# AdaLN transformer block: the first product of two scale column sums moved from VectorE to ScalarE, and q's first product behind a column

### What is the reference?

```python
mod = (silu(c) @ wmod).reshape(B, 6, 1, -1)          # c: (8, 512), wmod: (512, 3072)
sa, ca, ga, sb, cb, gb = (mod[:, i] for i in range(6))
ga, gb = guarded(ga), guarded(gb)                    # sign * max(|g|, 0.25)
h = layernorm(x) * (1 + ca) + sa                     # x: (8, 512, 512)
x = x + ga * attention(h)                            # 16 heads of 128, w_qkv (512, 6144), w_o (2048, 512)
h = layernorm(x) * (1 + cb) + sb
x = x + gb * ffn(h)                                  # dequantised int32 weights, hidden 1408
```

### Which lines change?

ScalarE multiplies the first block of the scale columns of chunks 2 and 3 by its c, behind its copy of chunk 0 and of chunk 1, and writes the product to a buffer of its own. VectorE's first operation on these two columns is then the second product, with ScalarE's as the addend, in place of a first product by itself; chunk 1's modulation stays behind the first operation on chunk 2. On TensorE, the scale column of chunk 2 is put ahead of q's first product.

```diff
+ACT_FIRST = (2, 3)
...
+        first_products = {k: v_sum[:, n * P:(n + 1) * P] for n, k in enumerate(ACT_FIRST)}
...
+        def colparts_before(k):
+
+            return sum(KT - (c in ACT_FIRST) for c in DVE_COLS if c < k)
...
+            def col_first(k):
+
+                act.wait_ge(d_cols[k], 16)
+                act.activation(first_products[k], cols_in[:, k, 0, SCALE1, :], ACT.Copy,
+                               scale=cS[:, 0:1]).then_inc(s_colfirst, 1)
...
                 act.activation(hT_hl[:, HI, k, :], ps[k][:, :], ACT.Copy).then_inc(s_hhi, 1)
+                if k < len(ACT_FIRST):
+                    col_first(ACT_FIRST[k])
...
-                dve.tensor_scalar(total, cols(0), cS[:, 0:1], None, ALU.mult).then_inc(s_colpart, 1)
+                if k in ACT_FIRST:
+                    dve.wait_ge(s_colfirst, ACT_FIRST.index(k) + 1)
+                    dve.scalar_tensor_tensor(total, cols(1), cS[:, 1:2], first_products[k],
+                                             ALU.mult, ALU.add).then_inc(s_colpart, 1)
+                else:
+                    dve.tensor_scalar(total, cols(0), cS[:, 0:1], None, ALU.mult).then_inc(s_colpart, 1)
                 if between:
                     between()
-                for j in range(1, KT):
-                    dve.wait_ge(s_colpart, KT * n + j)
+                for j in range(2 if k in ACT_FIRST else 1, KT):
+                    dve.wait_ge(s_colpart, colparts_before(k) + (j - 1 if k in ACT_FIRST else j))
...
-                    pe.wait_ge(s_colpart, KT * (DVE_COLS.index(k) + 1))
+                    pe.wait_ge(s_colpart, colparts_before(k + 1))
...
             modulation_col(1, SCALE1)
             modulation_col(2, SHIFT)
+            modulation_col(2, SCALE1)
             pe.wait_ge(s_w0hi, 1)
             project_first_q([0], [], True, False, (HI,))
-            modulation_col(2, SCALE1)
             modulation_col(3, SHIFT)
```

More of the change, by code:

```diff
@@ L168, in adaln_block @@
                                                     sem("s_halves"))
-        s_colpart, s_cols, s_mod1 = sem("s_colpart"), sem("s_cols"), sem("s_mod1")
+        s_colpart, s_colfirst, s_cols, s_mod1 = sem("s_colpart"), sem("s_colfirst"), sem("s_cols"), sem("s_mod1")
         s_part, s_parthi, s_partlo, s_row, s_guard, s_rowdone = (sem("s_part"), sem("s_parthi"), sem("s_partlo"),
```

### Where does the old version spend its time?

The page is one execution under the profiler, slowest core; times in us unless marked ns, Lnnn a source line. Parts: engine busy times, 40 slices in busy tenths (PEclk is TensorE's granted clock), DMA queues, the critical chain, the costliest instruction groups (busy, mean ns, idle before and its releaser), DMA issues.

```text
span 309.3 us, 4240 instructions; the slowest of 8 cores (307.7 to 309.3 us)
## 1 busy us (share of the span) xinstructions
PE 302.1 (98%) x1442; PEld 253.6 (82%) x1442; DVE 225.9 (73%) x406; ACT 186.8 (60%) x357; POOL 127.7 (41%) x112
## 2 busy tenths in 40 slices
PE   7899999999999999999999999999999999999994
PEld 7788888888888888888878888888887999888883
DVE  2888888878788877969888867759787958333335
ACT  5468468767768686765586695855782437353210
POOL 1153845889564555637275645553610210000000
PEclk9999999999999999999999999999999999999999
DMA  7992992266542961555243341300410009500003
GB/s 184 299 327 66 243 259 90 62 210 186 183 150 70 284 220 67 176 210 192 80 155 110 132 162 46 136 0 0 141 64 0 3 0 291 220 1 2 0 0 140
DMA packets 12727, 39.90 MB, mean 129 GB/s; under 512 B 1824, under 2 KB 2080, under 8 KB 12192
## 3 DMA queue, kind: packets, MB, share of 16 engines
q1 hardware_dynamic: 12272, 39.21, 40.9%
q10 hardware_dynamic: 432, 0.40, 0.4%
HBM read 38.55 MB, written 1.05 MB: 128 GB/s over the span
## 4 chain that ended last, share of the span: by engine, by line
PE 77%; issue 18%; DMA 2%; DVE 1%; ACT 1%; POOL 0%; POOLq 0%; SPq 0%
PE bank L1023 71%; DMA res<-x 2%; PE bank L1039 1%; PE bank L1154 1%; PE bank L1101 1%; PE bank L1250 1%; PE bank L1163 0%; ACT hF L549 0%; PE bank L1150 0%; PE bank L1104 0%; PE bank L1129 0%; POOL hT_hl L412 0%; ACT prob L586 0%; PE bank L1134 0%; POOLq L80 0%
## 5 line engine op out<-in xcount | busy, mean ns | idle before, releaser
L1023 PE MATMUL bank<-hT_hl,w_hl 128*128 128x512 f32 (+1 forms) x676 | 153.1, 382 | 0.0
L1023 PEld LDWEIGHTS bank<-hT_hl,w_hl 128*128 128x128 f32 x676 | 123.4, 188 | 24.8 <-issue 0.4
L380 POOL TENSOR_TENSOR w_hl<-wqkv_raw,w_hl 128x512 fp32r<-128x512 f32 x48 | 61.7, 1298 | 32.4 <-ACT w_hl L471 28.7
L1023 PE MATMUL bank<-wo_hl,v_hl 128*128 128x512 f32 x208 | 50.5, 390 | 0.0
L502 ACT ACTIVATE bank<-bank,neg_max 128x512 f32<-128x512 f32 x62 | 40.7, 657 | 11.4 <-DVE neg_max L716 11.4
L1023 PE MATMUL bank<-k_hl,q_hl 128*128 128x512 f32 x192 | 46.1, 389 | 0.0
L1023 PEld LDWEIGHTS bank<-wo_hl,v_hl 128*128 128x128 f32 x208 | 38.9, 188 | 8.0
L716 DVE TENSOR_REDUCE neg_max<-bank 128x1 f32<-128x512 f32 x64 | 42.0, 687 | 0.8 <-PE bank L1023 0.7
L1023 PEld LDWEIGHTS bank<-k_hl,q_hl 128*128 128x128 f32 x192 | 36.0, 188 | 7.5
L401 POOL TENSOR_TENSOR wo_hl<-wo_raw,wo_hl 128x512 fp32r<-128x512 f32 x16 | 20.6, 1296 | 30.2 <-ACT wo_hl L485 30.2
L406 POOL TENSOR_TENSOR v_hl<-v_sum,v_hl 128x512 fp32r<-128x512 f32 x15 | 19.4, 1296 | 25.1 <-ACT v_hl L532 24.9
(11 more groups left out here) (140 smaller groups left out, 388.3 us busy)
## 6 DMA issues: line engine op xcount, KB each, us to landing
w_int<-wffn SPq DMA_DIRECT2D x15, 768.0 KB, 5.8
wqkv_raw<-wqkv SPq DMA_DIRECT2D x15, 512.0 KB, 5.6
wqkv_raw<-wqkv SPq DMA_DIRECT2D x18, 256.0 KB, 3.5
wo_raw<-wo SPq DMA_DIRECT2D x16, 256.0 KB, 3.5
wqkv_raw<-wffn SPq DMA_DIRECT2D x3, 768.0 KB, 5.3
w_int<-wmod_cols SPq DMA_DIRECT2D x4, 512.0 KB, 9.7
hF<-wmod_rows SPq DMA_DIRECT2D x4, 512.0 KB, 9.2
res<-x SPq DMA_DIRECT2D x4, 256.0 KB, 5.4
```

The lines of the kernel that those rows point to most:

```text
L380: return pool.tensor_tensor(w_hl[:, h % 2, LO, cols], wqkv_raw[:, h % 2, a, :, :].rearrange("p k n -> p (k n)"), as_f32(w_hl[:, h % 2, HI, ...
L1023: ins = pe.matmul(out_, lhsT_hl(left), rhs_hl(right), start=start and n == 0, stop=stop and n == len(passes) - 1)
```

### How long did it take before?

| what | value |
|---|---|
| time, median of 3 | 311.25 us (310.88 to 311.53) |
| profiled execution, its time | 311.19 us |
| span of its slowest core (core 1) | 309.3 us |
| spans of all cores | 307.7 to 309.3 us |
| granted TensorE clock | 0.998 to 1.000 |
| TensorE busy | 302.1 us, 98% |
| VectorE busy | 225.9 us, 73% |
| ScalarE busy | 186.8 us, 60% |
| GpSimd busy | 127.7 us, 41% |
| chain that ended last | TensorE 77%, issue 18%, DMA 2%, VectorE 1%, ScalarE 1% |
| ScalarE copies 128x512 to k_hl, mean | 599 ns |
| ScalarE copies 128x1024 to w_hl, mean | 1051 ns |

### Faster or slower?

New time over old: 1.006, so slower.

The changed kernel took 313.31 us (median of 7, 312.19 to 313.72), the kernel before 311.18 us beside it (median of 7, 310.64 to 311.53). The ratio is 1.006, with a 95% interval of 1.0047 to 1.0074: slower, and outside the range of 310.9 to 312.3 that was given.

A forecast was written before the change was run, and what follows sets the result against it. It took a ring of VectorE, TensorE and ScalarE to bound the kernel at about 12 to 20 us: column 0.25 late plus q's product 0.23, less 0.1 of wait, gave +0.4, to 311.6 us, range 310.9 to 312.3.

The forecast's parts named there:

- VectorE's second product: On chunk 2's scale column, expected at 15.98 to 16.34 us, after ScalarE's product and before chunk 1's modulation.
- ScalarE's product: Behind ScalarE's first copy, which ends at 15.67 us: estimated at 0.3 us for 128 columns, signalling at about 15.9.
- a little earlier: At chunk 3's scale column: TensorE would start it at about 19.5 us, with VectorE ready slightly before.
- What the order costs: Chunk 2's column 0.25 us late plus 0.23 for q's product, less 0.1 of TensorE's wait: +0.4 us.
- q's product behind the column: On TensorE at chunk 2: no longer fills the wait from 16.34 to 16.8 us, so costs 0.23 of its own.
- The delay of chunk 1's modulation: On VectorE, done at 16.4 us rather than 15.86; ScalarE's modulation of chunk 1 moves from 15.96 to about 16.5.
- That TensorE passes its delay on to the end: Behind the scale columns TensorE has work to the span's end, so its delay there should delay the end.
- the likeliest case: Whole kernel: +0.4 us, to 311.6 us; a time within 0.2% was given 0.6, slower 0.28, faster 0.12.

### Why was the prediction wrong?

- **The main cause: a product that reads both operands from SBUF stands still while GpSimd reads SBUF.** The prediction took VectorE's second product at 0.35 us, the length it has with its total in PSUM. The change put the first product into an SBUF buffer, so that the second one reads two SBUF operands, just when GpSimd splits the weights of q and k with subtractions of 1.27 us. On five of eight cores one of these products took 1.23 to 1.44 us, and chunk 3's scale column started 1.2 us late on TensorE on the median core (5.52 against 4.36 us, from the start of VectorE's last product of chunk 1). With ScalarE's products put into PSUM in place of SBUF and all else of the change kept (but for one more wait of ScalarE, for the bank), the product took 0.35 or 0.36 us on every core and the kernel took 311.04 us, 1.0001 times the kernel before (0.9991 to 1.0011). With the kernel before left as it was but for VectorE's own first products in SBUF, it took 312.23 us, 1.0046 times (1.0029 to 1.0063). So the loss goes with the operand, and neither with ScalarE nor with the order. This last kernel's loss is in part that of its first products, which went from SBUF to SBUF and were held up as well.
- **The step that failed** is the one that said VectorE would have chunk 3's column "a little earlier" than TensorE wants it, at about 19.5 us. It was priced by the instruction's shape alone. The change's own line showed both operands, and in the profile before GpSimd's subtraction ran from 17.16 to 18.43 us on core 1, where two of VectorE's products for chunk 3 start at 17.93 and 18.32. With the operand in PSUM the step holds: on all eight cores TensorE reached chunk 3's column without a wait for VectorE. The Trainium skill, in "SBUF — State Buffer", section "Who interferes with whom", says that a VectorE instruction with two SBUF inputs contends with a GpSimd instruction that reads SBUF; by the Trainium skill, "SBUF — State Buffer", section "Summary: rules for kernel authors", the second to issue is blocked until the first has finished. The trace agrees, but for the last 0.2 us (below): on one core 0.36 us without the subtraction, 1.30 with it.
- **What the order costs** was forecast as 0.4 us, and was the right mechanism at too large a size. With the operand in PSUM all of the change's order is in place: chunk 3's column came 0.26 us later (4.62 against 4.36), and the time is 0.3 us above the kernel before by the medians, inside the noise of the measurement. Of that, q's product behind the column makes about 0.2: alone it moved the column by 0.18 us, near the 0.13 forecast (0.23 less the 0.1 of wait that it fills). ScalarE's product was taken at 0.3 us and measured 0.39, but it began 0.1 us before the record of the copy ahead of it ended.
- **The delay of chunk 1's modulation** was foreseen and costs at most about 0.1 us by itself. ScalarE modulated chunk 1 1.54 us after the start of its first copy (13.47 to 15.01), where it was 0.89 before (15.07 to 15.96). With the products in PSUM and the modulation put ahead of VectorE's operation again, chunk 2's column started only 0.1 us earlier, counted from that first copy (2.08 against 2.18 us), as it still waits for ScalarE's product; the time was 311.09 us beside 311.04.
- **That TensorE passes its delay on to the end** held: the median core's span grew by 0.9 to 1.1 us in the profiled executions (column: 1.2), with TensorE's busy time about as before (301.6 against 302.1 us on the slowest core).
- **The direction** was right in the likeliest case (slower by 0.1%), but the chances put most weight on no change, 0.6 on a time within 0.2%, and the size was far off: 0.4 us were forecast and 2.1 measured.
- **What stays open: the rest of the 2.1 us.** In three of the seven executions of the changed kernel no core was under a granted clock of 0.996, and they took 312.2 us, 1.0 above the kernel before; this is about what the late columns account for. The other four took 313.3 to 313.7, each with a core at 0.994 or 0.995. In a later execution of the same kernel, with a core at 0.991, TensorE was at 1.2 GHz from about 12 to 15.3 us, behind a wait of 1.40 us for a transfer and ahead of the columns that the change touches, while a wait of 1.40 us that the change did cause, on another core in the first profiled execution, was followed by no lower clock. In that set the changed kernel came out at 1.0026 (1.0002 to 1.005), and 6 of 11 of its executions had such a core, against 6 of 23 of the kernel before. Whether the new waits of TensorE make such executions more frequent isn't shown. Eight transposes put into the new waits gave 1.002 (1.0005 to 1.0035), with 2 of 11 such executions, which decides nothing.

### What carries over to other kernels?

Before work is handed from one engine to another, look at where the hand-over buffer lies, and count the SBUF operands of the instruction that reads it: a VectorE instruction with two of them, beside a GpSimd instruction that reads SBUF, can cost up to the rest of that one. A running total in PSUM keeps it to one. In a trace the sign is an instruction that is several times as long as its twin of the same line and shape, without idle time before it: put GpSimd's timeline next to it.

### What was not expected of the hardware?

- The blocked product starts to run a little before GpSimd's recorded end. With 0.36 us for the product itself, core 7 gives 16.81 + 1.30 - 0.36 = 17.75 against GpSimd's end at 17.95, and core 6 gives 15.47 against 15.67: 0.2 us ahead in both. The profile's times of GpSimd are rough, so this may lie in the record.
- GpSimd's casts hold the product up as its subtractions do. On core 5 of the changed kernel a cast ran from 13.99 to 14.60, and the product that started at 14.03 took 0.72 us in place of 0.36.
- It goes the other way too. On core 4 of the changed kernel VectorE's product had started first (14.57), and GpSimd's subtraction took 1.41 us in place of 1.27.
- With VectorE's own first products in SBUF, the product from SBUF to SBUF took 0.28 us where the one into PSUM took 0.35, and it too was held up beside GpSimd, up to 1.40 us. The Trainium skill, in "SBUF — State Buffer", section "Who interferes with whom", counts this operation among those that can use both of VectorE's port pairs, one of which is GpSimd's; the 1.40 agrees with it.
